# Small VectorE operations, weight loads, readout sums, an FFN layer and identity products moved to other places of a recurrent block

**Profiler page.** One profiled execution on the slowest core, in us unless ns is written; L12 is line 12 of the kernel. 1 busy time (PEld: TensorE's weight loads), 2 busy tenths in 40 slices (PEclk: granted clock), 3 DMA queues, 4 the chain that ended last, 5 costly groups with the idle time before them and its releaser, 6 DMA issues.

```text
span 1293.7 us, 29576 instructions
## 1 busy us (share of the span) xinstructions
PE 986.0 (76%) x7066; PEld 864.9 (67%) x7066; DVE 1212.3 (94%) x6183; ACT 861.3 (67%) x2792; POOL 1006.0 (78%) x2108
## 2 busy tenths in 40 slices
PE   5777778877777777777777777777777777777786
PEld 3666667766666666666666666666666666666786
DVE  4899999999999999999999999999999999999941
ACT  3576666777777777777767777777776777776531
POOL 3788778788888888888888888878888888877732
PEclk9898988999999999999999999999999999998899
DMA  4211111011111101111110111111011111101000
GB/s 147 66 31 30 33 33 21 20 35 33 35 35 35 21 20 35 34 34 36 35 22 18 35 34 34 36 35 23 21 32 34 34 35 33 25 18 28 5 8 7
DMA packets 163135, 41.60 MB, mean 32 GB/s; under 512 B 135312, under 2 KB 152976, under 8 KB 162960
## 3 DMA queue, kind: packets, MB, share of 16 engines
q1 hardware_dynamic: 162688, 39.67, 14.0%
q10 hardware_dynamic: 272, 0.03, 0.0%
HBM read 28.46 MB, written 9.11 MB: 29 GB/s over the span
## 4 chain that ended last, share of the span: by engine, by line
DVE 70%; issue 14%; ACT 7%; PE 5%; SPq 1%; POOL 1%; DMA 1%; ACTq 0%; DVEq 0%; POOLq 0%
DVE S L827 22%; DVE Pk L793 18%; DVE PS L817 9%; ACT PS L585 7%; DVE PS L809 6%; DVE delta L799 5%; DVE cst L852 2%; PE PS L1162 2%; DVE gate_t L867 1%; PE PS L1111 1%; DVE bo L844 1%; DVE shift L860 1%; SPq L318 1%; PE PS L1122 1%; DVE cmv L856 1%
## 5 line engine op out<-in xcount | busy, mean ns | idle before, releaser
L454 POOL TENSOR_TENSOR bS<-S,vb_ring 128x96 f32<-128x96 f32 (+1 forms) x1024 | 417.3, 408 | 215.5 <-DVE S L827 213.6
L580 ACT ACTIVATE G<-S,r_ring 128x96 f32<-128x96 f32 (+1 forms) x1024 | 406.4, 397 | 81.4 <-DVE S L827 34.6
L585 ACT ACTIVATE PS<-PS 128x96 f32<-128x96 f32 (+1 forms) x1024 | 267.8, 262 | 283.1 <-PE PS L1111 142.8
L1111 PE MATMUL PS<-bS,ident 128*128 128x96 f32 x1024 | 239.7, 317 | 246.2 <-DVE PS L809 243.6
L1111 PEld LDWEIGHTS PS<-bS,ident 128*128 128x128 f32 x1024 | 157.1, 193 | 338.2 <-DVE PS L809 336.4
L445 POOL TENSOR_TENSOR Pq<-S,q_ring 128x256 f32<-128x256 f32 x512 | 377.5, 737 | 0.7 <-DVE S L827 0.7
L827 DVE SCALAR_TENSOR_TENSOR S<-PS,r_ring,G 128x96 f32<-128x96 f32 (+1 forms) x1024 | 350.0, 342 | 12.1 <-ACT PS L585 8.8
L1122 PE MATMUL PS<-Pq,ident 128*128 128x128 f32 x2048 | 275.3, 281 | 33.9 <-POOL Pq L445 33.9
L809 DVE TENSOR_TENSOR PS<-delta,PS 128x96 f32<-128x96 f32 (+1 forms) x1024 | 293.5, 287 | 2.9 <-POOL bS L454 0.7
L793 DVE TENSOR_TENSOR Pk<-S,PS 128x96 f32<-128x96 f32 (+1 forms) x1024 | 286.9, 280 | 3.2
L799 DVE TENSOR_REDUCE delta<-Pk 128x3 f32<-128x99 f32 (+1 forms) x1024 | 287.1, 280 | 1.2
(11 more groups left out here) (102 smaller groups left out, 1156.2 us busy)
## 6 DMA issues: line engine op xcount, KB each, us to landing
q_ring<-q_scratch SPq DMA_DIRECT2D x32, 256.0 KB
kn_ring<-kn_scratch SPq DMA_DIRECT2D x32, 256.0 KB, 2.9
vb_scratch<-vb_st SPq DMA_DIRECT2D x32, 128.0 KB, 4.8
vb_ring<-vb_scratch SPq DMA_DIRECT2D x32, 128.0 KB, 2.1
bo_own<-bo SPq DMA_DIRECT2D x256, 8.0 KB, 1.9
x_in<-x_dram SPq DMA_DIRECT2D x32, 64.0 KB
out_dram<-o_st SPq DMA_DIRECT2D x32, 64.0 KB
kn_scratch<-kn_st SPq DMA_DIRECT2D x126, 16.0 KB
```

The lines of the kernel that those rows point to most:

```text
L454: nc.gpsimd.tensor_tensor(bS[:, HALF[h]], S[:, (g - 1) % SR, HALF[h]], vb_ring[:, c % 2, 1, HALF[h], s].unsqueeze(2).to_broadcast([P, ROWS ...
L580: nc.scalar.activation(G[:, HALF[h]], S[:, (g - 1) % SR, HALF[h]], ACT.Copy, scale=r_ring[:, c % 2, 1, s:s + 1]).then_inc(G_ready[h], 1)
L585: nc.scalar.activation(U[h], pre[h], ACT.Tanh).then_inc(U_ready[h], 1)
L1111: nc.tensor.matmul(PS[:, A, 0:ROWS[0] * N], ident[:, :], bS[:, HALF[0]].rearrange("p i j -> p (i j)"), start=False, stop=True, skip_group_ ...
```

**Old kernel.**

- median of 3 executions: 1295.61 us (1294.44 to 1296.4)
- profiled execution, its own time / span: 1295.5 us / 1293.7 us
- busy share of VectorE, GpSimd, TensorE, ScalarE: 94%, 78%, 76%, 67%
- chain that ended last, by engine: VectorE 70%, issue 14%, ScalarE 7%, TensorE 5%
- VectorE busy from 320 to 480 us: 159.34 of 160 us
- granted TensorE clock, mean: 0.974
- granted clock / VectorE busy, 100 to 120 us: 0.75 / 18.51 of 20 us
- granted clock / VectorE busy, 140 to 160 us: 0.99 / 19.37 of 20 us
- granted clock / VectorE busy, 160 to 180 us: 0.83 / 19.04 of 20 us
- granted clock / VectorE busy, 200 to 220 us: 0.83 / 19.03 of 20 us
- granted clock / VectorE busy, 320 to 480 us: 1.00 / 159.34 of 160 us
- VectorE's blend (L827) waiting for ScalarE's tanh (L585): 8.8 us in 15 waits, longest 2.3
- GpSimd's copy into Pk (L435) waiting for vb_ring, in the first 80 us: 6.8 us, once

**Reference program.**

```python
def step(S, inp):                       # 512 steps in sequence; S is (batch 8, 4 blocks, 32, 32)
    logits_t, k_t, v_t, beta_t, q_t = inp
    mask = top-2 of logits_t
    sm = softmax(logits_t)
    uw = mask * sm / (sum(mask * sm) + 1e-8)
    kn = k_t / (norm(k_t) + 1e-6)
    retrieved = einsum('bnij,bnj->bni', S, kn)
    outer = (v_t - retrieved)[..., :, None] * kn[..., None, :]
    S_upd = tanh(beta_t[..., None] * S + outer)
    S_new = (1 - uw) * S + uw * S_upd
    Sq = einsum('bnij,bj->bni', S_new, q_t)
    return S_new, einsum('bn,bnd->bd', sm, Sq * Sq * sigmoid(Sq))

x = x + layernorm(cell(layernorm(x)))   # k, v, beta, q, logits are projections of silu(x @ W_in.T)
h = silu(x1n @ w1.T * s1) * (x1n @ w2.T * s2)
h = gelu(h @ h1.T * sh1)
h = gelu(h @ h2.T * sh2)
x = x + layernorm(h @ w3.T * s3)
```

**Change tried.** VectorE: `chosen_scale` goes from place 2 slot 2 to place 3 slot 1, `key_scales` from place 1 slot 2 to place 1 slot 0, `gap` changes slots with the second `key_sums` (place 13, slots 2 and 1), and the first two gate products go from (1,0), (2,0) to (2,0), (2,2). The weight loads of turn 0 are issued after chunk 1's transfers, w3 last; GpSimd's scalings of the weights and ScalarE's scalings of h1 move to later places. In the turn before chunk 0, ScalarE issues its two stores of keys after the router pieces of its place 4. TensorE's readout sums spread over places 0 to 7 and FFN layer h1 over places 6 to 10; there are more identity products in turns 1 to 3.

```diff
             for k in TURNS:
-                if k == 0:
-                    for dst, src, loaded in (
-                            (w1[:, :], w1T, w1_loaded), (s1[:, :], w1_s, w1_loaded),
-                            (w3[:, :, :], w3T.rearrange("(m p) n -> p m n", p=P), w3_loaded), (s3[:, :], w3_s, w3_loaded),
-                            (h2 ...), (sh2 ...), (s2 ...), (h1 ...), (sh1 ...), (w_out ...), (w2 ...)):
-                        sync.dma_start(dst, src).then_inc(loaded, 16)
                 if real(k + 4):
                     load_x(k + 4)
...
                 if real(k + 1):
                     load_r(k + 1)
+                if k == 0:
+                    for dst, src, loaded in (
+                            (w1 ...), (s1 ...), (h2 ...), (sh2 ...), (s2 ...), (h1 ...), (sh1 ...), (w_out ...), (w2 ...),
+                            (w3 ...), (s3 ...)):
+                        sync.dma_start(dst, src).then_inc(loaded, 16)
                 if real(k + 2):
                     store_q(k + 2)
...
-            SCALE_AT = ((0, 5), (0, 8), (0, 9), (0, 10), (0, 11), (0, 12), (0, 15), (1, 0), (1, 2), (1, 3), (1, 4), (1, 5),
-                        (1, 8), (1, 9), (1, 10), (1, 11), (1, 12), (1, 15), (2, 4), (2, 5))
+            SCALE_AT = {(1, 0): 0, (1, 2): 1, (1, 3): 4, (1, 4): 5, (1, 5): 6, (1, 8): 7, (1, 9): 8, (1, 10): 9, (1, 11): 10,
+                        (1, 12): 11, (1, 15): 12, (2, 3): 13, (2, 4): 14, (2, 5): 15, (2, 9): 16, (2, 10): 17, (2, 11): 18,
+                        (2, 12): 19, (3, 10): 2, (3, 12): 3}
...
             def act_between(p, k):
-                if k == -1 and p == 4:
-                    store_kn_rest()
...
                     if p == 4:
                         soft(k + 1)
                         weights(k + 1)
+                        if k == -1:
+                            store_kn_rest()
...
-                if (k, p) in ((1, 2), (1, 4), (1, 6), (1, 11)):
-                    scale_h1((2, 4, 6, 11).index(p))
+                if (k, p) in ((1, 2), (1, 11), (1, 13), (1, 14)):
+                    scale_h1((2, 11, 13, 14).index(p))
...
-            GATE_AT = ((1, 0), (2, 0), (3, 0), (3, 2), (4, 0), (4, 1), (4, 2), (5, 0))
+            GATE_AT = ((2, 0), (2, 2), (3, 0), (3, 2), (4, 0), (4, 1), (4, 2), (5, 0))
...
-                    if at == (13, 1):
-                        key_sums(1, c)
-                    if at == (13, 2):
-                        gap(c)
+                    if k < 0:
+                        ...                     # as before
+                    else:
+                        if at == (13, 1):
+                            gap(c)
+                        if at == (13, 2):
+                            key_sums(1, c)
...
-                    if at == (1, 2):
+                    if at == (1, 0):
                         key_scales(c)
...
-                    if at == (2, 2):
+                    if at == (3, 1):
                         chosen_scale(c)
...
-            SUM_Q_AT = {0: (0, 3), 1: (3, 9), 2: (9, 15), 3: (15, 21), 4: (21, 26), 5: (26, 31), 6: (31, 32)}
-            H1_AT = {6: (0, 5), 7: (5, 9), 8: (9, 14), 9: (14, 16)}
+            SUM_Q_AT = {0: (0, 3), 1: (3, 8), 2: (8, 13), 3: (13, 18), 4: (18, 22), 5: (22, 26), 6: (26, 29), 7: (29, 32)}
+            H1_AT = {6: (0, 3), 7: (3, 6), 8: (6, 11), 9: (11, 14), 10: (14, 16)}
...
-            STAND_IN_AT = {-1: (15,), 0: range(CH), 1: range(7, 13), 2: range(7, 13)}
+            STAND_IN_AT = {-1: (15,), 0: range(CH), 1: range(6, 16), 2: range(6, 14), 3: (10,)}
 
-            def stand_in(n):
+            def stand_in(n, k):
+                bank = F
+                if k == 3:
+                    bank = SQ
+                    pe.wait_ge(bo_ready, 2 * k)
                 for i in range(n):
-                    nc.tensor.matmul(tile_of(F, i % MH), ident[:, :], ident[:, :], start=True, stop=True, skip_group_check=True)
+                    nc.tensor.matmul(tile_of(bank, i % MH), ident[:, :], ident[:, :], start=True, stop=True, skip_group_check=True)
...
                 if p in STAND_IN_AT.get(k, ()):
-                    stand_in(8 if k < 0 else 4 if p in (4, 5, 7, 9) else 5)
+                    stand_in(8 if k < 0 else 4 if p in (4, 5, 6, 7, 9, 14, 15) else 5, k)
```

More of the change, by code:

```diff
@@ L415, in _ @@
                     load_r(k + 1)
+                if k == 0:
+                    for dst, src, loaded in (
+                            (w1[:, :], w1T, w1_loaded), (s1[:, :], w1_s, w1_loaded),
+                            (h2[:, :, :], h2T.rearrange("(m p) n -> p m n", p=P), h2_loaded), (sh2[:, :], h2_s, h2_loaded),
+                            (s2[:, :], w2_s, h1_loaded),
+                            (h1[:, :, :], h1T.rearrange("(m p) n -> p m n", p=P), h1_loaded), (sh1[:, :], h1_s, h1_loaded),
+                            (w_out[:, :, :], W_out_rows.rearrange("r (c d) -> r c d", c=NI), w_out_loaded),
+                            (w2[:, :], w2T, w2_loaded),
+                            (w3[:, :, :], w3T.rearrange("(m p) n -> p m n", p=P), w3_loaded), (s3[:, :], w3_s, w3_loaded)):
+                        sync.dma_start(dst, src).then_inc(loaded, 16)
                 if real(k + 2):
@@ L555, in pool_between @@
                 if (k, p) in SCALE_AT:
-                    scale_weights(SCALE_AT.index((k, p)))
+                    scale_weights(SCALE_AT[(k, p)])
             for k in TURNS:
```

**Predicted.** VectorE was taken to bound the kernel from chunk 1 to chunk 31. The terms 6 + 2.4 + 1 - 0.2 gave 9.2 us less, 1286.4 us, range 1281.5 to 1291.5 us.

**Effect.** The edit saved 1.3% of the run time.

| | before | changed |
|---|---|---|
| median | 1295.72 us (1294.44 to 1296.4, 4 executions) | 1278.7 us (1277.98 to 1279.93, 4 executions) |
| ratio, with 95% interval | | 0.9871 [0.9857, 0.9884] |
| span of the profiled execution | 1293.7 us | 1276.1 us |
| VectorE busy | 1212.3 us | 1205.9 us |
| granted TensorE clock, mean | 0.974 | 0.995 |

The changed kernel is 17.0 us faster; the spans differ by 17.6 us. The forecast was 9.2 us.

What follows compares the result with a forecast made beforehand.

Steps and rivals of the forecast that it cites:

- what a tiny operation costs is decided by its slot: VectorE's places of lgap, uscale and rnrm: 0.06 to 0.08 us gained for each, 0.20 us per chunk, 6 us in 31 chunks.
- the wait for chunk 1's keys: ScalarE in chunk 0 waits 2.7 us behind eleven weight loads; with the loads behind, VectorE gains about 2.4 us once.
- the term for the granted clock: TensorE in turns 1 to 3: a higher clock removes VectorE idle time, about 1 us per dip, 1 us in sum.
- the moved sums and layer h1: TensorE: they even out its load but release nothing VectorE waits for; in the drain at most 0.5 us worse.
- The identity products: More of them in TensorE's turns 1 to 3 should raise the clock where it fell to 0.75 and 0.83: 1 us.
- The drain: The kernel's end: at most 0.5 us worse from the moved sums and layer h1.
- The start: ScalarE's stores of keys behind the router pieces shift little at the kernel's start.

**Why the time fell by 17.0 us and not by 9.2.**

**The cause of the outcome.** Two gains of some 6 to 8 us each make most of the 17.0 us (ratio 0.9871 [0.9857, 0.9884]). One is the granted clock of TensorE. The kernel before ran 61 us of its recurrence at 0.50, the 1.2 GHz of its two levels 1.2 and 2.4 GHz, the changed one 6.8 us. The new places of TensorE's readout sums, of layer h1 and of the identity products, put alone into the kernel before, ended the low stretches from chunk 2 to 31 in the profiled execution and took 7.6 us from the recurrence; the median of nine executions fell by 5.7 us, by the interval 3 to 6. The other is the VectorE slots: with the old ones put back the changed kernel took 1285.3 instead of 1278.7 us. The rest is the pause in chunk 0, where ScalarE waited for chunk 1's keys (2.4 us), and 1.0 us at the start.

**Right: what a tiny operation costs is decided by its slot.** The prediction took 0.06 to 0.08 us for each of three places, 6 us in all. Places 1, 2 and 13 went from 2.38, 2.40 and 2.40 us to 2.32 us, and undoing only this cost 6.0 us of recurrence. In slot 1 uscale and lgap cost nothing: in place 3, which took uscale in, VectorE goes from the blend to the product behind the slot in 0.41 us with and without it, because that product waits for the blend in any case. The slots that they left did not stay empty: the second sum of the keys and a gate product stand there now and take 0.13 us from start to start, where lgap took 0.21. So part of the saving is the operations themselves. In the old slot lgap lasted 287 ns and uscale 279 ns on average, in the new one 160 and 151 ns. lmax, a maximum over one tile in the same slot 2, lasted 150 ns all the time. In the old slot both start while GpSimd's decay of the state runs, and both end 0.01 to 0.03 us after it ends, in every chunk of the recurrence (lgap 627.34 to 627.63 us, the decay 627.15 to 627.61 us). The first two lgap of the kernel before stand in the same slot ahead of the recurrence, where no decay runs, and last 170 ns. The Trainium skill (SBUF — State Buffer, "Who interferes with whom") says that VectorE and GpSimd share one pair of ports, taken by `tensor_scalar` in its two-port modes and by instructions with both inputs in SBUF, and not by `tensor_reduce`; lgap, uscale and lmax agree with it, though no row shows in which mode lgap ran. No run here moved GpSimd's work alone, so the sharing is strongly suggested by the common ends and not shown by an experiment.

**Right in its mechanism, the wait for chunk 1's keys.** Forecast: 2.4 us back once the weight loads stand behind chunk 1's transfers. ScalarE's wait of 2.70 us went. Put back into the changed kernel, the loads in their old order, together with the scalings of the weights in their old places, gave a wait of 4.86 us and 5.0 us more time, all of it in chunk 0. So the parts don't add up: seen from the changed kernel this one is worth twice as much. ScalarE comes to the copy 1.0 us sooner there (39.72 against 40.74 us), and the keys land 1.1 us later (44.58 against 43.44 us); SyncE spent 10.13 us on issuing the four key stores behind the weight loads there, against 9.20 us in the kernel before and 2.46 us in the changed one. Why it took 10.13 and not 9.20 was not isolated.

**Wrong: the term for the granted clock.** The prediction gave it 1 us in turns 1 to 3 and said that the moved sums and layer h1 "release nothing that VectorE waits for". In the profiled executions the clock gave 7 to 8 us, and by the medians the new places of TensorE's work alone gave 5.7. Of the error of 7.8 us that is the greatest part, 5 to 7 us; 1.0 us more lies at the start. Two things failed. The price of a low stretch was read from VectorE's idle time in a few windows, about 1 us each, and then one such microsecond was counted. In the kernel before VectorE's window from 40 to 320 us alone shows 10.2 us of idle time, of which the pause in chunk 0 is 2.3; the same window of the changed kernel shows 3.4 us. And the reason for the falls was not looked for. The clock row of the page before showed 8 at two slices near its end, far from any identity product, so something in the repeated turn had to be at work. Behind chunk 2 that kernel had seven low stretches, and six of them began while VectorE was in place 10 or 11 of a chunk. TensorE around the one at 659.4 us, in chunk 16 of the kernel before (L1193 is the product with w3, place 10; L1162 is layer h2, place 11):

```profile
657.51 1.08 PE L1193 MATMUL PS<-w,g 128*128 128x128 f32 x8
659.52 0.74 PE L1111 MATMUL PS<-bS,ident 128*128 128x96 f32 x2 [0.93 <-DVE PS L809]
660.05 2.82 PE L1162 MATMUL PS<-g,h 128*128 128x128 f32 x12
```

**What it is.** TensorE's place 10 was thin. With layer h1 in places 6 to 9, place 10 held only the product with w3 and the recurrence's own. In chunk 11 of the changed kernel with the readout sums and h1 put back in their old places, TensorE had 2.22 us of work in the 4 us ahead of the fall; with two of h1's products in place 10 it had 2.88 us and the clock stayed at 1.00. With layer h1 alone back the time rose by 5.9 us and the clock fell around place 10 of eight chunks. A thin place alone does not decide it: one chunk before, the same four microseconds held 2.21 us of work and the clock stayed. The Trainium skill (TensorE: Matmul & The Clock Gate, "What's actually happening") says that a gate on TensorE's clock follows how busy the engine has lately been and knows two levels; these rows agree, with 1.00 and 0.50.

**How half the clock on a 76% busy engine reaches the end.** Over the whole run TensorE is not the longest engine (76% busy, VectorE 94%). But each step waits for one product in its queue, and six products of layer h2 from place 11 stand ahead of that of place 12. In chunk 11 of the kernel with the sums and h1 put back they took 2.93 instead of 1.60 us at half clock, VectorE's blend waited 0.68 us, and from its place 12 to 13 VectorE took 3.11 instead of 2.35 us.

**The identity products.** Forecast as the whole clock gain. Without the added ones the clock fell again at the end of chunk 1 and in chunk 2, where layers h1 and h2 don't run yet, and in the profiled execution nowhere behind in the recurrence. The kernel took 1281.7 us, 3.0 us more by the medians; the intervals overlap, and the profiled execution, the fastest of four, had a higher mean clock (0.991) than the others (0.980 to 0.988).

**Small terms.** The drain, the work behind the last step, was given at most 0.5 us of loss and 0.2 us in the sum; it took 56.2 us before and 56.3 us changed, and 54.7 to 57.3 us over all profiled executions. The start was said to shift little and won 1.0 us: ScalarE issued its two key stores (1.78 us) ahead of r_tok before, which began at 15.23 us, and r_tok begins at 13.40 us now. That these stores are the cause follows by exclusion: the first step began at 25.1 to 25.4 us in the changed kernel and in all five kernels with another part of it taken out, and at 26.1 and 26.6 us in the two with the old order of the stores.

**What stays open.** The four parts taken out one at a time (the added identity products, the places of the sums and h1, the order of the loads and scalings, the VectorE slots) cost 3.0, 7.1, 5.0 and 6.6 us, 21.7 us in sum where the change brought 17.0; the pause in chunk 0 is the one whose size was seen to depend on the rest. The share of the respread sums is not resolved. Moving layer h1 filled place 10 and thinned places 6 to 9 at once, and no run filled place 10 alone. Why a thin place 10 lets the clock fall in some chunks and not in others was not settled.

**What to carry to other kernels.**

When the clock row of a page has dips in the middle of a periodic kernel, find the place of the period in which they begin, and try to move work of TensorE into it; in this kernel products made only to keep TensorE busy were of use where there was no real work to move. Price a dip by the steps that it stretches (0.77 us for one of these), and multiply by the number of dips over the whole run, not by the engine's average load. Put tiny operations of the limiting engine where its next operation waits for a dependency in any case, and look for ones that last twice as long as their like.

**What the hardware showed that was not expected.**

- TensorE's granted clock fell to half with no long pause ahead of it: in chunk 11 of the changed kernel with the readout sums and layer h1 in their old places the pauses ahead of the fall were 0.85 and 0.93 us, with 2.22 us of work in 4 us.
- A 128x4 operation of VectorE lasted 287 ns in one slot and 160 ns in another, a 128x1 operation 279 and 151 ns, with the same operands. The long ones ended 0.01 to 0.03 us after a GpSimd operation that ran beside them, and the profile counts the whole time as busy.
- The same four key stores took SyncE 2.46 us to issue in the changed kernel, and 9.20 us in the kernel before, where eleven weight loads were issued ahead of them on the same queue.
